# x times sigmoid(x) from one ScalarE function in place of a tanh and VectorE products

**Trace summary.** How to read it: one execution, slowest core, us unless ns; L and a number is a source line. 1 busy time by engine, 2 the same in 40 slices (tenths; PEclk the granted TensorE clock), 3 DMA queues, 4 the chain that set the end, 5 groups by cost and what they waited for, 6 DMA issues and landing times. The chain is left out here.

```text
span 1683.0 us, 44063 instructions
## 1 busy us (share of the span) xinstructions
PE 1307.0 (78%) x18188; PEld 807.9 (48%) x18216; DVE 1277.2 (76%) x3341; ACT 636.2 (38%) x1349; POOL 270.2 (16%) x259
## 2 busy tenths in 40 slices
PE   2467987788877978798788878888779877954886
PEld 0132663256434753365445643564346544732775
DVE  5586778878878788969887898888887777635564
ACT  4251245213631354134422453236313541321674
POOL 1220022002300060005100320033000500010232
PEclk8577998889978998899889988999899779967998
DMA  8992100100110001000101101000100010030224
GB/s 237 304 304 76 27 9 9 26 24 5 28 26 20 9 21 33 14 14 21 30 4 24 24 9 25 24 12 21 26 20 15 15 27 20 9 117 32 77 75 132
DMA packets 129031, 81.70 MB, mean 49 GB/s; under 512 B 75201, under 2 KB 119553, under 8 KB 128834
## 3 DMA queue, kind: packets, MB, share of 16 engines
q1 hardware_dynamic: 125378, 69.94, 15.6%
q0 software_dynamic: 3456, 8.95, 1.7%
HBM read 27.72 MB, written 51.15 MB: 47 GB/s over the span
## 5 line engine op out<-in xcount | busy, mean ns | idle before, releaser
L1354 PE MATMUL ps<-wv,ident 128*128 128x512 f32 x320 | 177.6, 689 | 9.8 <-DVEq L1714 9.8
L742 POOL TENSOR_TENSOR dleaf<-mem 128x512 f32<-128x512 f32 x32 | 33.2, 1038 | 859.0 <-DVE mem L1556 733.0
L1743 DVE SCALAR_TENSOR_TENSOR state<-state,gam,ps 128x128 f32<-128x128 f32 x512 | 136.7, 339 | 4.5 <-PE ps L1257 4.5
L1703 DVE TENSOR_TENSOR nv<-kq,kq_blk 128x31 f32<-128x31 f32 (+15 forms) x248 | 113.9, 459 | 9.0 <-ACT mem L844 2.4
L1354 PEld LDWEIGHTS ps<-wv,ident 128*128 128x128 f32 x320 | 68.5, 224 | 100.3 <-issue 80.9
L1732 DVE TENSOR_TENSOR nv<-ps,nrm 128x512 f32<-128x512 f32 x64 | 44.2, 691 | 88.7 <-PE ps L1273 86.5
L235 PE MATMUL ps<-eleaf,wf 128*128 128x512 f32 x112 | 71.0, 768 | 41.0 <-DVEq L1714 28.0
L1273 PE MATMUL ps<-wv,hv 128*128 128x512 f32 x128 | 81.3, 721 | 14.9 <-ACT yt L890 14.5
L1709 DVE TENSOR_TENSOR kq<-kq,nv 128x31 f32<-128x31 f32 (+15 forms) x248 | 91.9, 371 | 1.1
L1178 PE MATMUL ps<-kq_pair 64*32 64x32 f32 x2048 | 58.0, 212 | 40.3 <-DVE ab L1625 28.3
L1257 PE MATMUL ps<-w,kend_t 32*64 32x128 f32 x2048 | 83.7, 279 | 5.3 <-issue 5.3
(11 more groups left out here) (314 smaller groups left out, 3169.5 us busy)
## 6 DMA issues: line engine op xcount, KB each, us to landing
slot_d<-row SPq DMA_DIRECT2D x16, 2064.0 KB, 22.0
xin<-slot_d SPq DMA_DIRECT2D x39, 129.0 KB, 2.1
a_d<-yt SPq DMA_DIRECT2D x8, 512.0 KB, 2.7
kq_blk<-a_d SPq DMA_DIRECT2D x32, 128.0 KB, 2.9
u_d<-kq SPq DMA_DIRECT2D x8, 512.0 KB, 2.6
ub<-u_d SPq DMA_DIRECT2D x128, 32.0 KB, 2.0
wall<-in_w SPq DMA_DIRECT2D x8, 512.0 KB, 8.4
xt<-in_xT POOLq DMA_DIRECT2D x8, 256.0 KB, 3.5
```

The costliest lines, as they stand in the source:

```text
L1354: pe.matmul(bw.t[:, :], ident[:, :], wv[:, 0:512], start=True, stop=True)
L1703: dve.tensor_tensor(prod, tu[:, 0:n, j:j + 1].broadcast_to([P, n, m]), na[:, j + 1:CH, j].unsqueeze(1).broadcast_to([P, n, m]), ALU.mult). ...
L1743: k = dve.scalar_tensor_tensor(out=state[:, hp, b, :], in0=state[:, hp, b, :], scalar=gam[:, hp, b:b + 1], in1=banks[j].t[:, DV * x:DV * x ...
```

**Timings so far.**

- median of 3 runs: 1688.64 us (1678.33 to 1689.68)
- profiled execution: 1684.73 us, span 1683.0 us
- busy: TensorE / VectorE / ScalarE / GpSimd: 1307.0 / 1277.2 / 636.2 / 270.2 us
- mean granted TensorE clock: 0.876 of full speed
- `ACT_TABLE_LOAD`, all lines: 37 (19 at L144, 8 at L828, 8 at L310, 2 at L295), 1.283 us each
- VectorE L350, first product of the feed-forward tiles: 32, 0.68 to 0.69 us each
- VectorE L355, second product: 32, 0.69 us each
- VectorE L1461, product of the tokens: 8, 0.693 us each
- VectorE L1469, L1474 (low rank), L332, L335 (gate): 31, 0.68 to 0.74 us each

**Task.**

```python
h = jax.nn.silu(conv)                                        # tokens
ab = (jax.nn.silu(h @ w_au + b_au) @ w_ad + b_ad)            # low-rank input of the decays
...                                                          # recurrence over the tokens, giving y
gate = jax.nn.sigmoid(jax.nn.silu(x @ w_u1 + b_u1) @ w_u2 + b_u2)
y = x + y @ w_out * gate
h2 = _rms(y, w_ffn)
y = y + jax.nn.silu(h2 @ w_ff1) * (h2 @ w_ff3) @ w_ff2       # 512 wide: four tiles of 128
```

**Modification.** At all four places ScalarE reads x and writes silu(x) with its function `Silu`; VectorE's products for it go, and so do the folded halves, three semaphores and three tiles. ScalarE now also frees the PSUM banks that VectorE freed. The sigmoid of the gate stays a `Tanh`. The waits that VectorE made ahead of the removed instructions are made by ScalarE.

```diff
     if stage == "tu":
-        act.wait_ge(w.a.drained.sem, w.a.emptied(c, "u1"))
-        act.activation(w.tu, w.zu, ACT.Tanh).then_inc(hd.tu_ready.sem, 1)
+        act.wait_ge(w.a.full.sem, w.a.filled(c, "u1"))
+        act.activation(w.zu, w.a.t[0:R, :], ACT.Silu, bias=hd.bu1[:, 0:1]).then_inc(w.a.drained.sem, 1)
...
-            act.wait_ge(hd.hid_ready.sem, hd.hid_ready.at(c, 2 * (stage - 2) + 1))
+            act.wait_ge(hd.hid_ready.sem, hd.hid_ready.at(c, stage - 1))
         act.wait_ge(w.a.full.sem, w.a.filled(c, f"f{stage}"))
-        act.activation(w.th[stage % 2], w.a.t[:, :], ACT.Tanh, scale=0.5).then_inc(hd.th_ready.sem, 1)
+        act.activation(w.th[stage % 2], w.a.t[:, :], ACT.Silu).then_inc(w.a.drained.sem, 1)
...
-    if stage == "zu":
-        dve.wait_ge(w.a.full.sem, w.a.filled(c, "u1"))
-        dve.tensor_scalar(w.zu, w.a.t[0:R, :], 0.5, hd.bu1[:, 0:1], ALU.mult, ALU.add).then_inc(w.a.drained.sem, 1)
-    if stage == "u1":
-        dve.wait_ge(hd.tu_ready.sem, hd.tu_ready.at(c, 1))
-        dve.scalar_tensor_tensor(out=w.zu, in0=w.tu, scalar=1.0, in1=w.zu, op0=ALU.add,
-                                 op1=ALU.mult).then_inc(hd.u1_ready.sem, 1)
...
     if stage in range(FT):
-        dve.wait_ge(hd.th_ready.sem, hd.th_ready.at(c, stage + 1))
-        dve.scalar_tensor_tensor(out=w.hid[stage], in0=w.th[stage % 2], scalar=1.0, in1=w.a.t[:, :],
-                                 op0=ALU.add, op1=ALU.mult).then_inc(w.a.drained.sem, 1)
         dve.wait_ge(w.a.drained.sem, w.a.emptied(c, f"f{stage}"))
-        dve.sem_inc(hd.hid_ready.sem, 1)
         dve.wait_ge(w.b.full.sem, w.b.filled(c, f"g{stage}"))
-        dve.tensor_tensor(w.hid[stage], w.hid[stage], w.b.t[:, :], ALU.mult).then_inc(w.b.drained.sem, 1)
+        dve.tensor_tensor(w.hid[stage], w.th[stage % 2], w.b.t[:, :], ALU.mult).then_inc(w.b.drained.sem, 1)
...
-        pool.tensor_scalar(hd.bu1[:, :], hd.bu1[:, :], 0.5, None, ALU.mult).then_inc(s_wout, 1)
-        pool.tensor_scalar(hd.wf2[:, :, :], hd.wf2[:, :, :], 0.5, None, ALU.mult).then_inc(s_wout, 1)
...
             act.wait_ge(conv_step.sem, conv_step.at(f, 4))
             if later(f):
-                act.wait_ge(au_ready.sem, au_ready.at(f, 1, 1))
-            act.activation(tz[:, :], cacc.rearrange("p b t -> p (b t)"), ACT.Tanh).then_inc(tz_ready.sem, 1)
+
+                act.wait_ge(hv_ready.sem, hv_ready.at(f, 1, 1))
+                b = bank_of[f"q{HP - 1}"]
+                act.wait_ge(b.full.sem, b.filled(f, f"q{HP - 1}", 1))
+            act.activation(h[:, :], cacc.rearrange("p b t -> p (b t)"), ACT.Silu, scale=2.0).then_inc(h_ready.sem, 1)
 
         def low_rank(f):
 
             b = bank_of["au"]
-            act.wait_ge(b.drained.sem, b.emptied(f, "au"))
-            act.activation(tau, zau[:, :], ACT.Tanh).then_inc(tau_ready.sem, 1)
+            act.wait_ge(b.full.sem, b.filled(f, "au"))
+            act.activation(au[0:R, :], b.t[0:R, :], ACT.Silu, bias=bau[:, 0:1]).then_inc(b.drained.sem, 1)
...
-        def silu_tokens(f):
...
-            dve.scalar_tensor_tensor(out=h[:, :], in0=tz[:, :], scalar=1.0,
-                                     in1=cacc.rearrange("p b t -> p (b t)"),
-                                     op0=ALU.add, op1=ALU.mult).then_inc(h_ready.sem, 1)
-
-        def low_rank(f):
...
-            dve.tensor_scalar(zau[:, :], b.t[0:R, :], 0.5, bau[:, 0:1], ALU.mult, ALU.add).then_inc(b.drained.sem, 1)
-
-        def silu_low_rank(f):
...
-            dve.scalar_tensor_tensor(out=au[0:R, :], in0=tau, scalar=1.0, in1=zau[:, :],
-                                     op0=ALU.add, op1=ALU.mult).then_inc(au_ready.sem, 1)
```

More of the change, by code:

```diff
@@ L193, in __init__ @@
         self.x_loaded = sig("head_x_loaded", 16)
-        self.tu_ready, self.u1_ready = sig("tanh_u_ready", 1), sig("u1_ready", 1)
         self.gated, self.y1_ready, self.xsum_ready = sig("gated", 1), sig("y1_ready", 1), sig("xsum_ready", 1)
         self.sq_ready, self.rs_ready = sig("sq_ready", 1), sig("rs_ready", 1)
-        self.h2_ready, self.th_ready, self.hid_ready = sig("h2_ready", 1), sig("th_ready", FT), sig("hid_ready", 2 * FT)
+        self.h2_ready, self.hid_ready = sig("h2_ready", 1), sig("hid_ready", FT)
         self.stat_step, self.norm_step = sig("row_stat_step", 2), sig("row_norm_step", 4)
@@ L213, in put @@
         other.rows, other.ranks = self.rows.on(rows), self.ranks.on(ranks)
-        other.x, other.zu, other.tu, other.gate, other.y1 = (room[n] for n in ("x", "zu", "tu", "gate", "y1"))
+        other.x, other.zu, other.gate, other.y1 = (room[n] for n in ("x", "zu", "gate", "y1"))
         other.sq, other.rs, other.h2, other.th = room["sq"], room["rs"], room["h2"], room["th"]
@@ L244, in head_on_tensor @@
     if stage == "u2":
-        pe.wait_ge(hd.u1_ready.sem, hd.u1_ready.at(c, 1))
+        pe.wait_ge(w.a.drained.sem, w.a.emptied(c, "u1"))
         fill(pe, c, w.b, "u2", hd.wu2[:, :], w.zu, settle)
@@ L255, in head_on_tensor @@
         pe.wait_ge(w.rows.drained.sem, w.rows.freed(c, "ff"))
-        pe.wait_ge(hd.hid_ready.sem, hd.hid_ready.at(c, 2 * FT))
+        pe.wait_ge(hd.hid_ready.sem, hd.hid_ready.at(c, FT))
         pe.wait_ge(hd.xsum_ready.sem, hd.xsum_ready.at(c, 1))
@@ L486, in attention @@
     hn = sb("hn", [P, NB, CH + 3])
-    cacc, tz = xt[:, :].rearrange("p (b t) -> p b t", t=CH), sb("tz", [P, TOK])
+    cacc = xt[:, :].rearrange("p (b t) -> p b t", t=CH)
     h, hv = sb("h", [P, TOK]), sb("hv", [P, TOK])
-    zau, au = sb("zau", [R, TOK]), sb("au", [R + 1, TOK])
-    tau = tz[0:R, :]
+    au = sb("au", [R + 1, TOK])
     mem = sb("mem", [P, HP, NB, CH])
@@ L551, in attention @@
     bn = bank(1, "norm", ["sq", "ss"])
-    room = hd.put(bd[0].t, bd[1].t, by.t, front_banks[1].t, x=xsq[:, :], zu=kq[0:R, 1, 0, :], tu=kq[0:R, 1, 1, :],
+    room = hd.put(bd[0].t, bd[1].t, by.t, front_banks[1].t, x=xsq[:, :], zu=kq[0:R, 1, 0, :],
                   gate=dend[:, 0, :], y1=dend[:, 1, :], sq=dleaf[:, 0, :], rs=dleaf[:, 1, :], h2=eleaf[:, 0, :],
@@ L567, in attention @@
     halo_ready, hn_ready, conv_step = sig("halo_ready", 1), sig("hn_ready", 1), sig("conv_step", 4)
-    tz_ready, h_ready = sig("tz_ready", 1), sig("h_ready", 1)
+    h_ready = sig("h_ready", 1)
     tau_ready, au_ready = sig("tau_ready", 1), sig("au_ready", 1)
@@ L608, in attention @@
     n_conv, n_const, n_late = 16 * len(conv_loads), 16 * len(loads), 16 * len(late_loads)
-    n_made = 13
+    n_made = 12
     def of_tile(t, i):
@@ L968, in body @@
                 act.wait_ge(kend_ready.sem, kend_ready.at(c, HP))
+                b = bank_of[f"kend{HP - 1}"]
+                act.wait_ge(b.full.sem, b.filled(c, f"kend{HP - 1}"))
                 head_on_scalar(act, last, room, "tu")
@@ L1086, in decays @@
                 if p == 0:
-                    pe.wait_ge(au_ready.sem, au_ready.at(f, 1))
+                    pe.wait_ge(bank_of["au"].drained.sem, bank_of["au"].emptied(f, "au"))
                 pe.wait_ge(b.drained.sem, b.freed(f, f"ab{p}"))
@@ L1416, in late @@
             pe.wait_ge(s_late, n_late)
-            pe.wait_ge(s_wout, 4)
+            pe.wait_ge(s_wout, 2)
             keys(Chunk(0), 0)
@@ L1451, in convolve @@
                                          in1=cacc, op0=ALU.mult, op1=ALU.add).then_inc(conv_step.sem, 1)
-        def silu_tokens(f):
[L1455 to L1460, removed]
-            dve.scalar_tensor_tensor(out=h[:, :], in0=tz[:, :], scalar=1.0,
-                                     in1=cacc.rearrange("p b t -> p (b t)"),
-                                     op0=ALU.add, op1=ALU.mult).then_inc(h_ready.sem, 1)
-        def low_rank(f):
-            b = bank_of["au"]
-            dve.wait_ge(b.full.sem, b.filled(f, "au"))
-            dve.tensor_scalar(zau[:, :], b.t[0:R, :], 0.5, bau[:, 0:1], ALU.mult, ALU.add).then_inc(b.drained.sem, 1)
-        def silu_low_rank(f):
-            dve.wait_ge(tau_ready.sem, tau_ready.at(f, 1))
-            dve.scalar_tensor_tensor(out=au[0:R, :], in0=tau, scalar=1.0, in1=zau[:, :],
-                                     op0=ALU.add, op1=ALU.mult).then_inc(au_ready.sem, 1)
         def driven(f):
@@ L1683, in solve @@
             dve.sem_inc(pace.sem, 2)
[L1684 to L1692, removed]
             dve.wait_ge(na_loaded.sem, na_loaded.at(c, 64))
@@ L1769, in body @@
                     norms(c)
-                    if nxt:
-                        silu_tokens(nxt)
                     for n in range(HP - 1):
@@ L1775, in body @@
                     scaled_rows(c, p)
-            if nxt:
-                low_rank(nxt)
             solve(c, nxt, last)
@@ L1822, in make_constants @@
             dve.memset(bsel[:, :, :], 0.0).then_inc(bsel_cleared, 1)
-            dve.tensor_scalar(bau[:, :], bau[:, :], 0.5, None, ALU.mult).then_inc(s_zero, 1)
             dve.wait_ge(bsel_cleared, 1)
@@ L1849, in first @@
             dve.wait_ge(s_zero, n_made)
-            silu_tokens(c)
-            low_rank(c)
-            silu_low_rank(c)
```

(6 more changed lines are left out.)

**Predicted.** VectorE's serial run of instructions in the solve was taken to set the time. Savings of 23, 4, 2 and 4 us sum to 33 us, giving 1656 us, with a range of 1642 to 1671 us.

**Outcome.** Run time went down by 1.6%.

The kernel after took 1657.77 us (median, 1651.55 to 1658.92) against 1684.01 us for the kernel before on the same chip; the ratio is 0.9836, with a 95% interval of 0.9804 to 0.9868. Two later comparisons with it gave 1648.77 us, 0.9854 (0.9813 to 0.9896), and 1648.11 us, 0.9825 (0.9785 to 0.9865). The three comparisons give 26 to 28 us saved, about 1.6%. One execution differs from another by up to 19 us in either kernel, so a single time says little here.

The account below looks back on a forecast made before the run.

Parts of the forecast that it names:

- Four products of 0.83 us in seven chunks, 23 us: In the solve, VectorE's serial run loses four feed-forward products in each of seven chunks with a head, saving 23 us.
- the state update wait for the solution's DMA: Behind the solve, the solution goes out by DMA sooner by the time saved, and the state update waits for it.
- The tokens' product, 0.6 us in seven chunks, 4 us: On VectorE ahead of the matrices' store, with next to no idle before it; seven give about 0.6 us each, 4 us.
- Nothing for the low-rank and gate products: Inside the chunks they lie in the shadow of the matrices' DMA, where the solve's first copy idles 29.9 us; nothing counted.
- The first chunk, 2 us: In the first chunk all runs as one chain, so the change saves about 2 us there.
- The last head, 4 us: Alone in the second block, it loses two products ahead of u2 and one at the end, about 4 us.
- A table load for the gate's Tanh, up to 5 us: If Tanh is not in Silu's set, eight loads of 1.28 us; at worst half show, 5 us against the gain.
- The granted clock falls by 3%, which costs up to 39 us: TensorE, busy 1307 us at clock 0.876, rests less and is granted 3% less: up to 39 us, ending at about 1695.
- the forecast's four terms: Feed-forward products in the solve 23 us, tokens' product 4 us, first chunk about 2 us, last head about 4 us.

**Why the prediction was right.**

The forecast was 1656 us, 33 us less than before, from a range of 1642 to 1671; measured were 1657.77 us and 26 us less, and 27 and 28 us less in two later comparisons. The main cause of the gain is that VectorE's instructions in the triangular solve are one serial run that sets the time, and the change takes four products out of it in each of seven chunks. With the feed-forward tiles alone changed, the kernel was 20 us faster than before (1654.9 against 1675.3 us); with an unused VectorE product put back in each of those tiles and all else as after, PSUM still freed by ScalarE, it was as slow as before (1674.8 against 1675.9 us). That is shown, not argued.

The saving was forecast 6 us too large. That the time itself came out within 2 us of the forecast is in part luck: the forecast started from 1688.64 us for the kernel before, and beside the kernel after the kernel before took 1684.01 us, so that the two errors cancel in most part.

Point by point, with a sum over the chunks in the means of two profiles before and three after; a front is the part of a chunk from its predecessor's last state-update tile to its last product that is stored:

- *Four products of 0.83 us in seven chunks, 23 us.* Right in cause, and the size nearly: between the step in front of the first tile and the step behind the last one the solves fell by 21.0 us. An undisturbed chunk lost the forecast 3.3 us there. In 9 of 21 chunks VectorE now came to the first tile before TensorE was done, and waited 0.6 to 0.75 us, which the forecast did not have:

```profile
1031.66 0.69 DVE L343 TENSOR_TENSOR dblk<-dpair,ps 128x512 f32<-128x512 f32 x1 [0.70 <-PE ps L234]
```

  The eight solves together fell by 26.8 us. Of the rest, 3.0 us lie behind the tiles: in the kernel before VectorE waited 0.6 to 1.4 us for TensorE's last feed-forward matmuls in three chunks of one profile and four of the other, and in the kernel after in none. The last 2.8 us lie ahead of the tiles, where VectorE's waits for ScalarE's drives and gate became shorter. One of the waits that went, in the kernel before:

```profile
882.81 0.89 DVE L362 BATCH_NORM_STATS2 st<-ps 128x6 f32<-128x128 f32 x4 [0.79 <-PE ps L263]
```

  The forecast also had the state update wait for the solution's DMA. In the stretch behind a solve the profiles put VectorE's idle time down to TensorE instead (2.50 us in a slow one and 0.45 us in an undisturbed one, for the matmuls of the next chunk's decays), so that this wait is not shown.
- *The tokens' product, 0.6 us in seven chunks, 4 us.* The size was right for a front that the clock leaves alone: 46.2 to 46.6 us before and 45.5 to 45.9, once 46.3, after; and between the two profiles without a disturbed front the sum fell by 4.0 us (320.1 and 316.1). But the mean of the sums fell by 0.9 us only, since two of the three profiles after had two fronts each at a clock of 0.70 to 0.76, which take 48.9 to 50.5 us, against one disturbed front in the two profiles before.
- *Nothing for the low-rank and gate products.* Right for the wait that the forecast named: the solve's first copy now idles 71.7 us for its DMA in place of 29.9, and the way from the store to that copy is no shorter (64.4 and 66.1 us). But the 2.8 us ahead of the tiles came with this part of the change: they stood at 91.3 us before, at 89.4 with all but the feed-forward tiles changed, and at 92.3 with the feed-forward tiles alone changed (one profile each). So these products were worth some 2 us by another way, the earlier drives and gate.
- *The first chunk, 2 us.* Mis-sized: 0.8 us. Ahead of the store only the tokens' product goes: VectorE's first `kq_leaf` instruction, which stands between the two, started at 77.4 and 77.1 us before and at 76.2 to 76.7 after, 0.7 us sooner in the mean. The two low-rank products (L1469, L1474) stand behind the store, in the kernel before at 131.92 and 133.36 us, where the solve waits for its DMA until 143.21. The step that was mis-sized is that all runs as one chain in the first chunk.
- *The last head, 4 us.* Right: from the last tile to the end 193.6 us before, 190.1 after.
- *A table load for the gate's Tanh, up to 5 us.* It did not come, and the 33 us had nothing for it. Both kernels have 37 loads, and none stands at the gate: here the Tanh ran with the tables that Silu had loaded. When two loads per gate were forced, the solves grew by 11 us in all, 1.7 to 2.8 us in five of the seven chunks: one load hides in ScalarE's idle time, and the gate starts 1.14 us later.
- *The granted clock falls by 3%, which costs up to 39 us.* Not so: the mean clock was 0.876 and 0.883 in two profiles before, 0.882, 0.898 and 0.881 in three after. Local falls are there in both kernels. In the stretch behind a solve, up to the second state-update tile, VectorE waits for TensorE, which has idled 3.7 us until VectorE's rows came and is then at half clock for a time that differs from chunk to chunk; such a stretch takes 12.5 to 13.8 us in place of 10.5 to 10.9. These stretches grew by 3.8 us in sum.

In the profiles the forecast's four terms came to 26.8 + 0.9 + 0.8 + 3.5 = 32 us, against 33. What it left out came to 2 us against the gain: 3.8 us more behind the solves and 1.7 us more at the DMA, less 3.3 us in the state-update tiles, whose mean clock went from 0.97 to 1.00 in about half of the chunks. The profiles so show 29.6 us saved and the medians 26 to 28; with spreads of up to 19 us from execution to execution this split is good to a few us. That a shorter solve makes the low clock likelier behind it is not shown, and the counts speak against it: over all profiles with two spare matmuls in each pause, 10 stretches of 30 are over 12 us with one product per tile and 9 of 24 with two.

Six spare matmuls in place of two in the 3.7 us pause held every such stretch of chunks 1 to 6 to 10.3 or 11.7 us, in two profiles. With more of them at the feed-forward tiles too, one stretch of six took 13.1 us, and the kernel took 1640.6 us, 0.9794 of the kernel before. With the spare matmuls behind the solve taken away, the kernel took 1659.75 us, some 10 us more than the kernel after in its two later comparisons, and every such stretch took 11.8 to 12.9 us.

**What to carry to other kernels.**

Find the engine whose run has no gaps, and count an instruction taken out of it from its start to the start of the next that needs it (0.83 us here), not by its busy time (0.68 us); instructions that stand in a wait for a DMA that stays are worth nothing to that wait (the low-rank and gate products here), unless another chain runs through them. Where TensorE idles and another engine then waits for it, look at the granted clock behind that idle time: here matmuls ran at half clock behind pauses of 3.4 and 3.7 us, and with spare matmuls in the pause the stretch behind it was never over 12 us in 12, against 9 times in 18. Take several profiles of both kernels, and count the events in every variant that was profiled, before a difference of 3 us in one chunk is put down to the change.

**What the runs showed of the hardware that was not expected.**

- Fewer matmuls took longer. Without the four spare matmuls behind the solve the stretch from the solve's end to VectorE's second state-update tile had TensorE busy 9.63 us at a clock of 0.62 and lasted 12.17 us; with them, in an undisturbed chunk, it was busy 9.72 us at 0.99 and lasted 10.70 us. The Trainium skill, "TensorE: Matmul & The Clock Gate", section "HAM oscillation — how this bites in real kernels", says that idle gaps send the clock down and that what follows runs slowly; the traces agree, with 3.44 us and 3.70 us of idle time ahead of matmuls at double their duration.
- The stretches at half clock are only in part tied to the program: of chunks 1 to 6 the kernel after had four slow ones behind the solve in one execution, one in another and again the first four in a third. Its time went from 1640 to 1654 us within six executions on one chip.
- In this kernel a Tanh behind three Silu needed no table load between them (37 loads before and after). An `ACT_TABLE_LOAD` took 1.283 us, which is the figure of the Trainium skill, "ScalarE: Activation LUTs", section "What ACT_TABLE_LOAD costs"; the further 1.38 us of draining that it adds for a switch do not show here, where a second load starts 1.29 us after the first and the activation 1.29 us after that (835.62, 836.91, 838.20).
